# The moving operand of the gram product read from PSUM in place of its SBUF copy

**Profile.** The page is one execution under the profiler, slowest core; times in us unless marked ns, Lnnn a source line. Parts: engine busy times, 40 slices in busy tenths (PEclk is TensorE's granted clock), DMA queues, the critical chain, the costliest instruction groups (busy, mean ns, idle before and its releaser), DMA issues.

```text
span 713.3 us, 15910 instructions
## 1 busy us (share of the span) xinstructions
PE 575.0 (81%) x6229; PEld 372.8 (52%) x6229; DVE 441.4 (62%) x831; ACT 298.7 (42%) x519; POOL 444.8 (62%) x448
## 2 busy tenths in 40 slices
PE   2784889675758586978696997995859999979988
PEld 1562556454545455655554665673636665544343
DVE  4247787864848465868485774885857858760020
ACT  0421254443425344546343555563435556631212
POOL 6778777777777777777777777777777740000000
PEclk9996699797979898999797998998989999989999
DMA  7335142515151765151517651425166514025000
GB/s 172 114 87 115 24 100 47 118 26 120 24 118 25 162 150 125 26 121 24 121 26 158 153 123 29 97 48 119 26 145 156 120 33 97 2 43 127 1 0 0
DMA packets 95575, 59.19 MB, mean 83 GB/s; under 512 B 67132, under 2 KB 83132, under 8 KB 95516
## 3 DMA queue, kind: packets, MB, share of 16 engines
q1 hardware_dynamic: 78404, 39.65, 25.9%
q0 software_dynamic: 13312, 13.66, 9.9%
q10 hardware_dynamic: 3800, 5.02, 2.2%
HBM read 37.83 MB, written 20.46 MB: 82 GB/s over the span
## 4 chain that ended last, share of the span: by engine, by line
POOL 44%; PE 22%; issue 16%; DVE 9%; DMA 4%; ACT 4%; SPq 1%; POOLq 0%; DVEq 0%; ACTq 0%
POOL emb L441 44%; PE ps_gm L556 2%; DMA scaled_d<-emb 1%; PE ps_a L678 1%; PE ps_a L668 1%; PE ps_b L678 1%; DVE v L1160 1%; PE ps_b L668 1%; PE ps_q L569 1%; DVE mov L1169 1%; DMA gram<-in_L_rec_Wd 1%; PE ps_a L661 1%; ACT sq L850 1%; PE ps_b L686 1%; PE ps_y L668 1%
## 5 line engine op out<-in xcount | busy, mean ns | idle before, releaser
L441 POOL DMA_INDIRECT emb<-in_tbl,idx x416 | 437.8, 1052 | 135.0 <-issue 121.6
L1160 DVE TENSOR_REDUCE v<-sq 128x32 f32<-128x1024 f32 x64 | 78.0, 1219 | 53.3 <-ACT sq L850 47.0
L547 PE MATMUL ps_tr<-ident,emb 128*128 128x128 f32 x208 | 40.1, 313 | 77.8 <-DMA emb<-in_tbl,idx 73.5
L547 PEld LDWEIGHTS ps_tr<-ident,emb 128*128 128x128 f32 x208 | 27.9, 159 | 114.4 <-DMA emb<-in_tbl,idx 89.3
L556 PE MATMUL ps_gm<-gbd,emb_t 128*128 128x128 f32 x416 | 70.1, 314 | 19.1 <-ACT emb_t L824 18.6
L569 PE MATMUL ps_q<-wbd,xe 104*128 104x128 f32 x512 | 83.6, 315 | 2.3 <-DMA xe<-scaled_d 2.0
L847 ACT COPY cen<-ps_y 128x1024 f32<-128x1024 f32 x64 | 64.7, 1011 | 43.9 <-PE ps_y L588 38.2
L1169 DVE TENSOR_TENSOR mov<-cen,r 128x1024 f32<-128x1024 f32 x64 | 78.5, 1226 | 2.2
L569 PEld LDWEIGHTS ps_q<-wbd,xe 104*128 104x128 f32 x512 | 73.6, 222 | 5.5 <-issue 3.0
L824 ACT COPY emb_t<-ps_tr 128x512 f32<-128x512 f32 (+1 forms) x64 | 32.3, 505 | 97.3 <-PE ps_tr L547 96.8
L556 PEld LDWEIGHTS ps_gm<-gbd,emb_t 128*128 128x128 f32 x416 | 60.2, 219 | 23.6 <-ACT emb_t L824 22.0
(11 more groups left out here) (201 smaller groups left out, 791.5 us busy)
## 6 DMA issues: line engine op xcount, KB each, us to landing
scaled_d<-emb SPq DMA_DIRECT2D x32, 416.0 KB, 4.9
xe<-scaled_d SPq DMA_DIRECT2D x64, 208.0 KB
emb<-in_tbl,idx POOLq DMA_INDIRECT x416
gram_d<-gram SPq DMA_DIRECT2D x16, 256.0 KB
gram<-in_r_dense_t ACTq DMA_DIRECT2D x1, 2048.0 KB, 10.7
gram_d<-gram SPq DMA_DIRECT2D x16, 128.0 KB
f_sb<-gram_d SPq DMA_DIRECT2D x8, 256.0 KB
f_sb<-gram_d SPq DMA_DIRECT2D x12, 98.0 KB
```

The lines of the kernel that those rows point to most:

```text
L441: nc.gpsimd.indirect_dma_start(emb[parity][:, n * D:(n + 1) * D], None, tables[n], bass.IndirectOffsetOnAxis(ap=idx[parity][:, n:n + 1], a ...
L547: last = tr(ps_tr[:, m * P:(m + 1) * P], emb[par][:, c0:c0 + P], ident[:])
L1160: nc.vector.tensor_reduce(v2[:], sq[:].rearrange("e a g j p -> e (a g j) p"), AX.X, ALU.add).then_inc(s_v2, 1)
```

**Timings so far.**

| what | value |
|---|---|
| time, median of 3 (lowest, highest) | 718.17 us (716.62, 721.18) |
| span of the profiled execution (its own time is not given beside it) | 713.3 us |
| mean granted TensorE clock in it | 0.904 |
| busy: TensorE, VectorE, ScalarE, GpSimd | 575.0, 441.4, 298.7, 444.8 us |
| chain that ended last: GpSimd, TensorE, issue, VectorE, DMA, ScalarE | 44, 22, 16, 9, 4, 4% of the span |
| ScalarE, `cen` L847 and `sq` L850, mean | 1011 and 1033 ns |
| VectorE, sum L1160 and `mov` L1169, mean | 1219 and 1226 ns |

**Task.**

```python
x = layer_norm(dense_t @ Wd.T, gd, bd)                               # one 128-vector a sample
y = layer_norm(jnp.einsum('bnd,ed->bne', sparse_t, Ws), gs, bs)      # 26 embedding rows, gathered by ids
y = jnp.einsum('bne,pn->bep', y, Wsi)                                # mixed over the 26 tables to 32 features
y = layer_norm(y, gsi, bsi)                                          # over the 32 features
T = jnp.concatenate([x[:, None, :], jnp.swapaxes(y, 1, 2)], axis=1)  # 33 vectors a sample
Z = jnp.einsum('bnd,bmd->bnm', T, T)                                 # gram matrix; its lower triangle goes on
out = layer_norm(Zflat @ Wl.T, gl, bl) * mask
h = relu(concat([out, dense_t]) @ W_top1 + b_top1);  h = relu(h @ W_top2 + b_top2);  y = h @ W_top3
```

**Change tried.**

`mov` is computed from `ps_y` in PSUM instead of from `cen` in SBUF. So VectorE is now the last reader of `ps_y`, and a new semaphore `s_mr`, raised by that product, takes the place of `s_sq` (raised by ScalarE's square) where TensorE waits to write `ps_y`. `cen` is still written, since it is the stationary operand.

```diff
+        s_mr = sem("features_read")
@@ features (TensorE)
                 if k >= 1:
-                    pe.wait_ge(s_sq, UPP * H + k)
+                    pe.wait_ge(s_mr, UPP * H + k)
@@ layer1_dense (TensorE), last 512 samples
-                    pe.wait_ge(*((s_sq, NUNIT), (s_sq, NUNIT), (s_qt, NUNIT), (s_et, NUNIT))[h])
+                    pe.wait_ge(*((s_mr, NUNIT), (s_mr, NUNIT), (s_qt, NUNIT), (s_et, NUNIT))[h])
@@ moving (VectorE)
                 dve.wait_ge(s_r2, n)
                 m = mov[p][:].rearrange("e a g j q -> e (a g j) q")
-                tt(m[:, :, 0:PROJ], cen[p][:].rearrange("e a g j p -> e (a g j) p"),
-                   r2[:].rearrange("e a g j -> e (a g j)").unsqueeze(2).to_broadcast([P, UNIT, PROJ]), ALU.mult)
+                tt(m[:, :, 0:PROJ], ps_y[:].rearrange("e a (g j p) -> e a (g j) p", j=BPG, p=PROJ),
+                   r2[:].rearrange("e a g j -> e (a g j)").unsqueeze(2).to_broadcast([P, UNIT, PROJ]), ALU.mult
+                   ).then_inc(s_mr, 1)
```

More of the change, by code:

```diff
@@ L1167, in moving @@
                 m = mov[p][:].rearrange("e a g j q -> e (a g j) q")
-                tt(m[:, :, 0:PROJ], cen[p][:].rearrange("e a g j p -> e (a g j) p"),
-                   r2[:].rearrange("e a g j -> e (a g j)").unsqueeze(2).to_broadcast([P, UNIT, PROJ]), ALU.mult)
+                tt(m[:, :, 0:PROJ], ps_y[:].rearrange("e a (g j p) -> e (a g j) p", j=BPG, p=PROJ),
+                   r2[:].rearrange("e a g j -> e (a g j)").unsqueeze(2).to_broadcast([P, UNIT, PROJ]), ALU.mult
+                   ).then_inc(s_mr, 1)
                 dve.wait_ge(s_rs, n)
```

**Outcome.** The kernel now needs 1.5% less time.

| | before | after |
|---|---|---|
| time, median of 4 (lowest, highest) | 719.67 us (716.62, 726.29) | 708.66 us (706.87, 710.03) |
| ratio after to before, 95% interval | | 0.9852 [0.9812, 0.9892] |
| profiled execution, its own time | not given | 709.5 us |
| its span | 713.3 us | 707.7 us |
| mean granted TensorE clock in it | 0.904 | 0.928 |

The kernel became faster by 1.5%, 10.6 us by the ratio (0.0148 x 719.67).

A forecast was written before the change was run, and what follows sets the result against it. GpSimd's gathers were taken to bound the kernel to about 523 us, then TensorE, ScalarE and VectorE, and one unit's cycle after the last gather; -14 + 2 + 7 = -5 us gave 713 us, 8 in 10 between 704 and 724.

The forecast's parts named there:

- The gain of 13 to 17 us before 523 us: `mov`'s share of the gathers' lengthening should go: 0.3 to 0.4 us for each of some 44 units before 523 us.
- The hold while gathers set the pace: `ps_y` is held about 3 us longer, but TensorE mostly arrives later than that anyway; 2 us of loss allowed.
- The strongest way to a slower kernel that was named: TensorE, held at every unit, also limits before 523 us: gain only 4, losses 13, 727 us; slower by over 1%: 0.18.
- The hold after the last gather: TensorE arrives before `mov` ends, so the unit cycle is 7.2 against 6.2 us; eight units lose about 7 us.
- the first wait of 2 us: After the last gather, TensorE arrives at 609.35 where `mov` ended at 611.51; counted within the 7 us loss.
- the forecast cycle: One unit after the last gather: features 1.6, copy and square 2.0, sum to product 3.1, handovers 0.5, together 7.2 us.

**Why the prediction was right.**

The forecast was 713 us, from a gain of 14 us by gathers that are no longer lengthened, less 2 us by the hold of `ps_y` while gathers set the pace, less 7 us by it after the last gather. Measured were 708.66 us against 719.67, a ratio of 0.9852 [0.9812, 0.9892]. That is faster by over 1%, which had a chance of 0.36; a time within 1% had been thought likelier, at 0.46.

**The main cause.** Up to about 523 us GpSimd's gathers set the pace of the units, and a gather that began while VectorE multiplied two SBUF operands was lengthened, unless the product was nearly over: 1.54 us for one inside `mov`, 0.944 in the median. With `mov` read from PSUM the 416 gathers take 418.1 instead of 437.8 us, the last one ends at 561.05 instead of 582.19 us, and unit 55 of 64 is reached 19.1 us earlier.
**The gain of 13 to 17 us before 523 us** was sized well for `mov` itself: the gathers whose largest overlap was with it carried 14.9 us of lengthening up to 523 us, and 16.3 us in all. The lead at unit 49, near 522 us, was 18.0 us. All lengthening up to that unit fell by about as much, from 42.8 to 25.0 us; the other 3 us belonged to gathers beside other operations, mainly the scaling of `emb` (20.2 us over the whole trace before, 16.9 after), which the forecast left as it was.

**The hold while gathers set the pace: 2 us allowed, nothing left of it by unit 55.** With `ps_y` held until `mov` is done but `mov` read from SBUF as before, unit 55 starts its sum 0.2 us later than in the first trace of before; three traces of before are 4.7 us apart there. TensorE does wait for `mov`, 35.7 us in 28 waits, but its wait for gathers shrinks from 73.5 to 39.3 us: it arrives later at transposes that it would have waited for anyhow. The strongest way to a slower kernel that was named, TensorE becoming the limit also before 523 us, did come about for a while. In the changed kernel the chain of waits lies on TensorE, VectorE and ScalarE up to 238 us (in the kernel before it reaches the gathers near 105 us), and unit 9 starts its sum 8.1 us late. But the gathers hardly wait for it (1.5 us in all for a free buffer, 0.3 before). TensorE's own waits for gathers up to 246 us, 32.2 us before, are gone in exchange, and unit 14 is 4.9 us early.

**The hold after the last gather: 7 us forecast, 13.4 measured.** This term was mis-sized, in two ways. Its own sum was low: eight units at 7.2 instead of 6.2 us lose 8 us, and with the first wait of 2 us about 10, not 7. And the cycle was summed from durations at the faster clock. The last eight units took 64.5 us after and 51.0 before, 8.1 and 6.4 us for each. TensorE waited for `mov` in five of them, 8.8 us in all, and the granted clock of the stretch fell from 0.98 to 0.87, so part of the matmuls ran at the lower of the two levels, 1.2 instead of 2.4 GHz: the pair that opens the features took 1.03 instead of 0.60 us, eight projection matmuls 4.94 instead of 3.60 us. TensorE's program order puts these projection matmuls ahead of the next unit's work, and the forecast cycle left them out. Along the chain of waits of the stretch the matmuls at the lower clock took about 7 us more than the same ones in the trace of before (4.94 against 3.60 us, 4.19 against 2.74, 3.30 against 1.88, 2.49 against 1.88, and some 2.4 in three sets of features). By this estimate some 6 us of the 13.4 are the hold itself and the rest is the clock; no run held `ps_y` at an unchanged clock, so the split is not shown. That the two go together is: the stretch had 0.87 in both kernels with the hold there, 0.98 and 1.00 in the two without. With the last eight units put back as before the kernel took 702.84 instead of 708.66 us, and lost nothing from unit 57 on.

**That the sum came out near is in part luck: a gain and a loss, each too small, met.** In the traces: -19 + 0 + 13 = -6 us, as in the spans (713.3 to 707.7). The times show 10.6 us by the ratio, twice the forecast 5, since that trace of before is one of its shorter executions: three traces of it have 713.3, 716.2 and 720.7 us. Part of their difference lies in lengthened gathers (437.8, 439.5, 440.4 us) and part in the matmuls of the last layers at the lower clock (5.42, 7.12, 7.12 us for the same 12). How the rest of it comes about stays open.

**What to carry to other kernels.**

Where GpSimd's gathers set the pace, compare the mean and the median duration of a gather (here 1.052 and 0.944 us), and look inside which VectorE operation the long ones began: one with two SBUF operands costs them time even though VectorE is idle for over a third of the span, and moving one operand to PSUM gives it back. Sort the gathers by which of the two began first; a pair with the gather first proves nothing. Here the PSUM buffer held longer was free as long as its writer would otherwise have waited for something else, and was paid for in the stretch where that something had ended: cost a longer hold by stages, and try the old form for the last one (here 702.84 instead of 708.66 us). A wait of TensorE can cost more than its length when the granted clock falls behind it.

**What the runs showed of the hardware that was not expected.**

- VectorE never paid for the conflict: the product took 1226 ns with two SBUF operands and 1225 ns with one. All 53 gathers that began inside the product with two ended 0.80 to 0.85 us behind its end, so that they took up to 1.98 us; the 52 that began ahead of it kept 0.94 to 0.97 us.
- A wait of 1.82 us on TensorE was followed by slower matmuls (1.03 instead of 0.60 us, 4.94 instead of 3.60 us). Over the last eight units of the changed kernel the granted clock was 0.87 instead of 0.98, and the stretch grew by 13.5 us where the waits for `mov` are 8.8 us.
- The same 12 matmuls of the last layers took 5.42 us in two of seven traces and 7.07 to 7.12 us in the other five, whichever form `mov` had.
